# Expert numbers packed seven to an integer, loaded once per six tiles

### What is the reference?

```python
def _L0_ffn_ref(x, router_w, router_b, w1, w3, w2):        # E=4, F=1024
    ...
    top_p, top_i = jax.lax.top_k(probs, K)                 # K=2
    ...
    h = jax.nn.silu(jnp.einsum('td,edf->etf', xf, w1)) * jnp.einsum('td,edf->etf', xf, w3)
    expert_out = jnp.einsum('etf,efd->etd', h, w2)
    out = jnp.einsum('te,etd->td', gates, expert_out)

def _L1_ffn_ref(x, ..., Wg, Wu, Wd, sWg, sWu, sWd):        # E=8, I=512
    ...
    out = _swiglu(xf, sWg, sWu, sWd)
    for e in range(NUM_EXPERTS):
        out = out + w[:, e:e + 1] * _swiglu(xf, Wg[e], Wu[e], Wd[e])
```

### What does the change do?

The router counts tiles in twelve turns of six (72 numbers in each layer). VectorE combines the numbers of each turn's six tiles and of the last tile before them, three bits each, into one integer: 21 bits, built in float32 by six multiply-and-add instructions and one copy, and cast to an integer. TensorE's loop takes six tiles a turn: at the start of a turn it loads one integer and takes seven numbers out of it into registers, each by a shift and a mask. The first turn and the last (one tile and the closing down product in layer 0, five and the closing one in layer 1) are written out. The loops of the other engines stay at two tiles a turn.

```diff
+TURN = 6
+FIELD = 3
...
+        self.turns = self.tiles // TURN + 1
...
-    nt, E, S = moe.nt, moe.E, moe.tiles
+    nt, E, S = moe.nt, moe.E, TURN * moe.turns
...
-            link(red(eid_f[:], cmp_tile[:], AX.X, ALU.add))
-            link(dve.tensor_copy(st["expert"][:], eid_f[:]))
+            link(dve.tensor_scalar(eid_f[:, 0:1], idx_rev[:, 0:1], 0.0, None, ALU.mult))
+            link(red(eid_f[:, 1:], cmp_tile[:], AX.X, ALU.add))
+            field = lambda f: eid_f[:, f:f + S - TURN + 1:TURN]
+            link(dve.tensor_copy(packed_f[:], field(TURN)))
+            for f in reversed(range(TURN)):
+                link(dve.scalar_tensor_tensor(out=packed_f[:], in0=packed_f[:], scalar=float(1 << FIELD), in1=field(f),
+                                              op0=ALU.mult, op1=ALU.add))
+            link(dve.tensor_copy(st["packed"][:], packed_f[:]))
...
-            expert = lambda i: pe.value_load(st["expert"][0:1, bass.ds(i, 1)], min_val=0, max_val=moe.E - 1)
+            def experts_of(turn):
+
+                numbers = pe.value_load(st["packed"][0:1, bass.ds(turn, 1)], min_val=0, max_val=(1 << FIELD * (TURN + 1)) - 1)
+                return [pe.snap((numbers >> FIELD * f) & (moe.E - 1)) for f in range(TURN + 1)]
...
-            later = [None, None]
-
-            def body(i, p):
-                if routed and not p:
-                    later[1] = expert(i - 1) if within(i, 1, n + 1) else None
-                    later[0] = expert(i) if within(i, 0, n) else None
-                elif routed:
-                    later[1], later[0] = later[0], expert(i) if within(i, 0, n) else None
-                e, e_prev = later
+
+            def body(i, p, e_prev=None, e=None):
...
-            over_tiles(pe, n, body)
+
+            def tiles_of(turn, of=range(TURN)):
+                e = experts_of(turn)
+                for f in of:
+                    body(TURN * turn + f, f % 2, e[f], e[f + 1])
+
+            if not routed:
+                over_tiles(pe, n, body)
+            else:
+                turns = n // TURN
+                tiles_of(0)
+                with pe.Fori(1, turns) as turn:
+                    tiles_of(turn)
+                tiles_of(turns, range(n + 1 - TURN * turns))
```

More of the change, by code:

```diff
@@ L1086, in router @@
         cmp_cnt, cnt_t, end_a, end_b, start = sb("cmp_cnt", [P, E, nt]), sb("cnt_t", [P, E]), sb("end_a", [P, E]), sb("end_b", [P, E]), sb("start", [P, E])
-        cmp_tile, eid_f = sb("cmp_tile", [P, S, E - 1]), sb("eid_f", [P, S])
+        cmp_tile, eid_f = sb("cmp_tile", [P, S, E - 1]), sb("eid_f", [P, 1 + S])
+        packed_f = sb("packed_f", [P, moe.turns])
         PREb, TOTb = core.bank[2], core.bank[3]
@@ L1638, in layer @@
             "spare": sb("spare", [P, 1]), "slot": sb("slot", [P, 2, moe.nt], mybir.dt.int32),
-            "expert": sb("expert", [P, moe.tiles], mybir.dt.int32),
+            "packed": sb("packed", [P, moe.turns], mybir.dt.int32),
             "xs": core.slots_in[moe.layer], "zeroed": core.zeroed[moe.layer],
```

### What does the profiler show before the change?

The page is one execution under the profiler, slowest core; times in us unless marked ns, Lnnn a source line. Parts: engine busy times, 40 slices in busy tenths (PEclk is TensorE's granted clock), DMA queues, the critical chain, the costliest instruction groups (busy, mean ns, idle before and its releaser), DMA issues. The chain is left out here.

```text
span 2241.8 us, 49544 instructions
## 1 busy us (share of the span) xinstructions
PE 1868.5 (83%) x14492; PEld 1571.2 (70%) x14493; DVE 1123.9 (50%) x2545; ACT 823.1 (37%) x1725; POOL 843.3 (38%) x1379
## 2 busy tenths in 40 slices
PE   6999992039999999999994999999659969999997
PEld 5788881028878778778883677777547758877776
DVE  4788874543333333333332666666466654443443
ACT  3666664022222222222221666666432232222221
POOL 4677773741111111111112455555333313333333
PEclk9999996569999999999996999999879989999999
DMA  6522220221111111111112811111112222332232
GB/s 221 200 66 70 70 67 31 99 49 26 26 26 26 23 26 26 23 26 26 25 20 59 297 60 49 56 59 54 43 45 73 73 53 45 50 48 47 48 51 36
DMA packets 138894, 135.55 MB, mean 60 GB/s; under 512 B 30672, under 2 KB 128080, under 8 KB 138832
## 3 DMA queue, kind: packets, MB, share of 16 engines
q1 hardware_dynamic: 112816, 99.75, 14.6%
q0 software_dynamic: 26016, 35.01, 9.2%
HBM read 64.71 MB, written 61.61 MB: 56 GB/s over the span
## 5 line engine op out<-in xcount | busy, mean ns | idle before, releaser
L55 DVE TENSOR_TENSOR f0r_hT_low<-bank,f0r_hT_high 128x512 fp32r<-128x512 f32 x134 | 92.6, 691 | 394.0 <-ACT f0r_hT_high L1428 394.0
L1418 ACT ACTIVATE f0r_sg<-bank 128x512 f32<-128x512 f32 x134 | 80.1, 597 | 531.5 <-PE bank L1351 531.5
L1351 PE MATMUL bank<-high,f0r_xT_high 128*128 x536 | 186.4, 429 | 44.9 <-issue 44.0
L1551 POOL TENSOR_TENSOR f0r_turn_taken<-eps 128x1 f32<-128x1 f32 x67 | 12.3, 184 | 561.2 <-DVE f0r_index L1501 561.2
L725 ACT COPY a_weightsT<-bank 128x512 f32<-128x512 f32 x256 | 147.4, 589 | 73.0 <-PE bank L892 69.9
L1351 PE MATMUL bank<-low,f0r_xT_high 128*128 x536 | 168.9, 396 | 0.0
L1351 PE MATMUL bank<-high,f0r_xT_low 128*128 x536 | 168.3, 395 | 0.0
L720 ACT ACTIVATE a_scores<-a_scores 128x512 f32<-128x512 f32 x256 | 161.4, 642 | 10.8 <-POOL a_scores L386 9.6
L892 PE MATMUL bank<-ident,a_scores 128*128 128x128 f32 x1024 | 155.6, 280 | 2.8 <-issue 2.4
L386 POOL TENSOR_TENSOR a_scores<-a_scores,a_mx 128x512 f32<-128x512 f32 x128 | 131.8, 1040 | 45.8 <-DVE a_mx L521 45.7
L1418 ACT ACTIVATE f1r_sg<-bank 128x512 f32<-128x512 f32 x71 | 42.4, 597 | 288.4 <-PE bank L1351 288.4
(11 more groups left out here) (259 smaller groups left out, 4778.2 us busy)
## 6 DMA issues: line engine op xcount, KB each, us to landing
slots_in<-a_zeros SPq DMA_DIRECT2D x64, 258.0 KB, 2.8
f1r_xin<-slots_in SPq DMA_DIRECT2D x71, 128.0 KB, 2.3
f0r_xin<-slots_in SPq DMA_DIRECT2D x67, 128.0 KB, 2.0
a_ctxT<-ctx SPq DMA_DIRECT2D x64, 128.0 KB, 2.1
raw<-L_ffn_w SPq DMA_DIRECT2D x2, 4096.0 KB, 18.9
X<-a_xw SPq DMA_DIRECT2D x64, 128.0 KB, 2.0
sums<-a_xw SPq DMA_DIRECT2D x32, 128.0 KB, 1.8
raw_down<-L_ffn_w SPq DMA_DIRECT2D x1, 4096.0 KB, 23.5
```

The source lines that it names most:

```text
L55: return dve.tensor_tensor(out, whole, high.bitcast(F32), ALU.subtract)
L1351: last = pe.matmul(out, lhs(a, c), w(b, c), start=start and number == 0 and c == 0, stop=stop and number == 2 and c == chunks - 1)
L1418: act.activation(sg[:, r, :], Gb[r][:], ACT.Silu).then_inc(silu_done, 1)
L1551: pool.tensor_tensor(turn_taken[:, p:p + 1], core.eps[:], core.eps[:], ALU.add).then_inc(turns, 1)
```

### What were the times without the change?

| what | value |
|---|---|
| time, median of three runs | 2239.85 us |
| the profiled execution: its time, its span | 2243.47 us, 2241.8 us |
| TensorE matmul (PE) busy | 1868.5 us, 83% of the span |
| TensorE weight load (PEld) busy | 1571.2 us, 70% |
| VectorE (DVE) busy | 1123.9 us, 50% |
| ScalarE (ACT) and GpSimd (POOL) busy | 823.1 us, 37%; 843.3 us, 38% |
| mean granted TensorE clock | 0.941 |
| routed expert tiles of layer 0, of layer 1 | from 485.7 us to about 1185 us; from 1843 us to the end |
| one reduction of 128x128 to 128x32 in the router of layer 0, on VectorE | 286 ns |

### What did the forecast say?

TensorE's matmul stream was taken to bound the routed tiles. Of 94 us lost, about 30 would remain: 64 us off, less 7 us for mid-turn register work and 3 us for the routers, makes 2185 us, range 2165 to 2215 us.

### Faster or slower?

New time over old: 0.965, so faster.

The changed kernel takes 2161.01 us (median of four runs, 2156.06 to 2168.64) against 2241.5 us before (median of four, with one run more than the three of the table above): 80.5 us less, a ratio of 0.965 with a 95% interval of 0.963 to 0.967. The profiled execution took 2156.06 us, its span is 2154.3 us.

A forecast was written before the change was run, and what follows sets the result against it.

The forecast's parts named there:

- the price of a new turn's start: TensorE's routed tiles: one load fewer, some fourteen register operations (0.45 us) more; about 1.3 us a start, about 30 us in all.
- register work in mid-turn: TensorE's six-tile turns: register work that still shows between the matmuls, 7 us given back.
- the 94 us lost before: Stalls at TensorE's first gate matmuls in the old kernel: some 58 us in layer 0 and 36 us in layer 1.
- supplement of 0.16 us a gap: TensorE's routed tiles: the matmul stream loses about 0.16 us a gap more than the idle time shows.
- The bound: Routed tiles: TensorE bounds them, its matmul stream unbroken but for a tile's first gate matmul, which waits only for issue.
- the end of the odd tiles' stalls: Routed tiles: the change takes out the odd tiles' stalls, 0.25 us idle each in layer 0 before.
- the routers' links: Each router's chain: seven or so added links, each below 0.29 us, 3 us given back.
- The other engines: Routed loops: the other engines wait for TensorE there and should follow it; no size given.
- loads are a good part of a stall, the jump the rest: TensorE's tile starts: split of a stall, from a written-out pair without a jump that still stood 0.52 us.
- The way to a slower time: Six-tile loop's code fetched again, over 3 us in some twenty turns, ending near 2255 us; chance of slower 0.06.

### Why the time fell, and why by more than forecast

**The main cause.** TensorE's sequencer is held by each load of a number from SBUF (with its register work and check 0.6 us, from 710.5 to 711.1 us at the turn's start read in the trace after), and the matmul stream, which bounds these stages, runs dry meanwhile (idle 0.60 us, until 711.67 us). The change takes 206 loads to 24, and the two routed stages (the expert tiles of layer 0 and of layer 1) became 81.8 us shorter. Loaded singly in turns of six tiles the kernel took 2227.5 us; packed in turns of two tiles, 2191.5 us; both together, 2161.0 us, from 2241.5 us before. With seven single loads at each turn's start it took 2308.4 us, and there the loads stood 0.77 us apart, each in full view. By the stages' lengths in the traces, one of each kernel, the 81.8 us divide into 45.4 us for packing at two tiles a turn (206 to 70 loads), 10.2 us for fewer jumps back to the loop's start (66 to 20) at 70 loads, and 26.2 us for the last 46 loads saved. The jumps' share is uncertain: the long turn alone shortened the two stages by 9.3 us (697.1 and 381.0 us against 699.1 and 388.3), the times give about 13 us for it with single loads, and little beyond the measurement's uncertainty with packed ones. The loads' share is 70 us or so either way.

**The step that failed** is the price of a new turn's start. The prediction put it "at about 1.3 us, as before", and gave back 7 us more for register work in mid-turn; 24 starts and that work were to leave about 37 us of the 94 us lost before. The trace after has 11.0 us of idle time in 22 stalls, and with the prediction's own supplement of 0.16 us a gap (what the stream loses beyond the idle time) that is 14.5 us: 22.5 us less, nearly all of what the forecast missed (2185 us for 2161.0, below the low end of 2165).

The price was wrong in two parts. The fourteen shifts and masks were counted at the turn's start, 0.45 us. The trace has most of them elsewhere. These are the instructions on the matmuls' line of the changed kernel at one turn's start in layer 0, between the load (its check ends at 711.1 us) and the gate matmul at 711.67 us:

```profile
L1364 PEldq ALU_OP  x2: 36/38/41, 711.3 to 711.4; - x2
L1364 PEldq FUSED_REGOPS  x1: 46/46/46, 711.6 to 711.6; - x1
```

And these are the same kinds in the 48 us from there on, five of the turn's six tiles; the last line is of the whole kernel, where the kernel before had 1914 of the same:

```profile
L1364 PEldq ALU_OP  x111: 32/32/41, 711.8 to 759.2; - x111
L1364 PEldq FUSED_REGOPS  x62: 46/46/60, 712.5 to 759.0; - x62
...
L1364 PEldq ALU_OP  x2304: 32/32/41, 479.6 to 2143.2; - x192
```

The 390 more are 16 for each of the 24 turns (of FUSED_REGOPS there are 92 fewer, 1274 for 1366), and the profile doesn't say which of them are the shifts and masks; but only five register instructions (these three and two on other lines) stand ahead of the gate matmul, where three did before. The rest goes on among the matmuls, and the timeline shows no stall there. That mid-turn work was priced at 7 us and cost nothing that the trace shows. The other part is the load: the prediction took one load fewer at about the price of the added register work, so that 0.45 us came off and 0.45 us came on. These are the two loads at a turn's start in layer 0 before (its gate matmul came at 714.14 us), with the checks behind them, and the one load at the start after (gate matmul at 711.67 us):

```profile
L1324 PEldq TENSOR_LOAD <-m_expert x2: 296/298/299, 712.4 to 713.1; - x2
L1324 PEldq SEQ_ASSERT  x2: 18/18/18, 713.0 to 713.7; - x2
...
L1336 PEldq TENSOR_LOAD <-m_packed x1: 308/308/308, 710.5 to 710.5; - x1
```

Two loads took 1.3 us (712.4 to 713.7), the one takes 0.6 us (710.5 to 711.1): 0.7 us came off, not 0.45. From the check to the gate matmul went about 0.4 us before and 0.55 us after: some 0.1 us came on, not 0.45. The gate matmul had come 1.34 us after it was due, and it now came 0.76 us after. Besides, 1.3 us was the price of layer 0: in layer 1 the 35 stalls before made 30.3 us, 0.87 us each and 1.03 with the supplement, so that its twelve starts were priced too high by the rows at hand.

**What was right.** The bound (TensorE's stream, broken only at a tile's first gate matmul), the end of the odd tiles' stalls, and the routers' links: 3 us forecast, 1.7 us in each layer measured. The other engines followed. The loss of 94 us before came out (the stages gave up 81.8 us and 14.5 us of stalls remain, 96 us together), in part by luck: 93 stalls of 74.3 us with 0.16 us added to each make 89 us. The guess that "loads are a good part of a stall, the jump the rest" was too kind to the jump. The rows it rested on, 0.52 us without a jump and 1.18 us with one, would give the jump 0.66 us; in turns of six tiles with a packed load for every two, a start with the jump stood 0.61 us and those without it 0.47 and 0.48 us. The sum did not use that guess.

**The way to a slower time** was that a loop of six tiles would be fetched again each turn, over 3 us each. It did not happen. The page's row of the instruction queue, after (packets, MB, share):

```profile
q8 instruction: 39, 0.64, 0.1%
```

Before it was 34 packets and 0.56 MB, so five packets came on and not some for each of twenty turns; that a loop's code would pass through this queue was not tested. The stalls rule the 3 us out by themselves: the longest by issue was 0.8 us in layer 0 and 0.6 us in layer 1.

### What carries over to other kernels?

Where a loop's data-dependent addresses are loaded into registers on the engine that bounds the loop, count the loads and look for idle time that ends in "issue" at the places where they stand: in this kernel a load cost its distance to the next (0.77 us), not its record (0.30 us). Pack several small numbers into one integer and take them out with register arithmetic, which in this kernel went unseen between matmuls. Making the turn longer without saving loads brought little here (13 of 80 us), and gathering the single loads at the turn's start made this kernel slower than it had been.

### What did the runs show of the hardware that was not expected?

Seven loads in a row stood 0.77 us apart although a load's record is 0.30 us, and the records of one round (0.30 of load, 0.15 and 0.05 of register work, 0.02 of check) sum to 0.52 us; a quarter of a microsecond a round is in no record. The Trainium skill, in "Perfetto Trace Analysis", section "Per-engine timelines", says that for an instruction of the sequencer only its execution is recorded, and that the next is fetched and decoded only behind it; the trace agrees with that, the distance being longer than the sum of the records.

With seven loads a turn TensorE stood without a matmul from about 734.5 to 739.4 us, and the granted clock behind it was 0.50, the level of 1.2 GHz, until about 744.6 us (0.84 in the microsecond from 744.3), with TensorE busy without a gap; then it was 1.00, 2.4 GHz. With the stalls of the kernels before and after, of up to 1.4 us, it was 1.00 on the average of the routed stage of layer 0. The Trainium skill, in "TensorE: Matmul & The Clock Gate", Part 1, names the same two levels. So the seven loads a turn cost 104 us in stalls and, by what is left of the stages' difference, some 50 us more in clock.
